# An adaLN block on eight cores: a new head, with modulation columns by one-column matmuls, decays by token, and weights stored by matrix

## The edit

- SA and CA: TensorE multiplies each 128x128 tile of the loaded `w_mod` by one column of silu(c) and adds up in PSUM. Before, ScalarE, GpSimd (SA) and VectorE (CA) scaled and added rows, and TensorE summed them over the partitions.
- The decay rates are made with tokens on the partitions. One transpose in the middle of projection B puts the 96 pairs of chunk and head on the partitions, and one scan makes all running sums, now positive.
- Pair 0's sums are broadcast by one-hot matmuls (`pick`); DRAM serves pairs 1 to 15.
- A block of `w_blocks` holds one matrix per piece (B, X, C, Z), where each piece held one part of the contraction of all four.
- `hT_hi` of parts 2 and 3 is made from PSUM, and a part of `hT_lo` by GpSimd. Also in the second norm.
- The branch of SyncE, ScalarE and VectorE stands earlier in their streams; that of TensorE stands behind pair 0's projections, as before.

```diff
-X_, B_, C_, Z_ = range(4)
+FAR = 1e30
+B_, X_, C_, Z_ = range(4)
 SA, CA, GA, SB, CB, GB = range(6)
...
+        pick = e_hT[0:CH, GB - GA, 0:2 * RC * P].rearrange("p (c n) -> p c n", c=RC)
...
                 sp.dma_start(w_raw[0][:, part], w_blocks[0, :, part]).then_inc(raw_first[k], 16)
             load_out_weights(0)
             load_block(1)
             load_out_weights(1)
-            sp.wait_ge(scan_step, RC)
-            sp.dma_start(cum_rows, cum_r[:]).then_inc(cum_stored, 16)
-            sp.wait_ge(cum_stored, 16)
-            load_cums(0)
+            sp.wait_ge(scan_step, 1)
+            sp.dma_start(cum_rows[:, 0:1], cum_r[0:HEADS, P - 1:P], allow_slow_non_contiguous=True).then_inc(cum_stored, 16)
+            for c in range(OC):
+                sp.dma_start(cum_rows[:, 1 + c * P:1 + (c + 1) * P], cum_r[(c + 1) * HEADS:(c + 2) * HEADS, :])\
+                    .then_inc(cum_stored, 16)
+            sp.wait_ge(cum_stored, 16 * RC)
+            load_cums(1)
             block_split(sp, 0)
             load_block(2)
-            load_cums(1)
             load_mod(GA)
+            sp.wait_ge(ohi_ready, 1)
+            sp.wait_ge(olo_ready, 1)
+            sp.wait_ge(wsums_step, 2)
+            load_out_weights(2)
             def step(cur, nxt):
...
             sp.wait_ge(flag_ready, 1)
             with sp.If(sp.value_load(carry_flag[0:1, 0:1].bitcast(I32)) != 0):
                 carried()
+            block_split(sp, 1)
+            load_block(3)
...
+            hT_low(0, 0, slice(0, ROWS))
             for piece in range(4):
                 split_low(0, piece)
+            split_low(1, 0)
+            decayed_c(0)
+            for piece in range(1, 4):
+                split_low(1, piece)
...
-            def hT_high(n, k, tokens):
+            def hT_high(n, k, bank, vec, tokens):
+                act.wait_ge(modcol_ready, 2 * (n // KT + 1))
                 if n >= KT:
                     act.wait_ge(zT_psum, PAIRS)
-                h_raw_made(act, n)
-                nc.scalar.copy(hT_hi[:, k, tokens], h_raw[:, k, tokens]).then_inc(hhi_ready, 1)
-            def modulate_last(n, bank, vec, tokens):
-                act.wait_ge(modcol_ready, 2 * (n // KT + 1))
-                if n >= KT:
-                    act.wait_ge(hlo_ready, KT)
+                    act.wait_ge(hlo_ready, KT - 1)
+                    act.wait_ge(hlo_pool, 1)
+                if k < 2:
+                    h_raw_made(act, n)
+                    nc.scalar.copy(hT_hi[:, k, tokens], h_raw[:, k, tokens]).then_inc(hhi_ready, 1)
+                    return
                 act.wait_ge(xnT_psum, n + 1)
-                nc.scalar.activation(h_raw[:, KT - 1, tokens], ps[bank][:, 0:tokens.stop], ACT.Identity,
-                                     bias=mod_col[:, vec, KT - 1:KT], scale=mod_col[:, vec + 1, KT - 1:KT])\
-                    .then_inc(hraw_act, 1)
+                nc.scalar.activation(hT_hi[:, k, tokens], ps[bank][:, 0:tokens.stop], ACT.Identity,
+                                     bias=mod_col[:, vec, k:k + 1], scale=mod_col[:, vec + 1, k:k + 1])\
+                    .then_inc(hhi_ready, 1)
             act.wait_ge(cols_loaded, 16)
             nc.scalar.activation(cc[:, 1, :], col[:, COL_COND:COL_COND + KT], ACT.Exp, scale=-1.0)\
                 .then_inc(silu_exp, 1)
             fetch_table(ACT.Sqrt)
-            act.wait_ge(silu_ready, 1)
-            for k in range(KT):
-                if k == 1:
-                    row_std(0, RC)
-                act.wait_ge(wmod_first[SA * KT + k], 16)
-                nc.scalar.activation(w_mod_sb[SA][:, k, :], w_mod_sb[SA][:, k, :], ACT.Copy, scale=cc[:, 3, k:k + 1])\
-                    .then_inc(sa_scaled, 1)
+            row_std(0, RC)
...
+            b_columns(0)
+            act.wait_ge(scan_step, 1)
+            nc.scalar.activation(halo_factor[:, 0:1], cum_r[0:HEADS, P - 1:P], ACT.Exp, bias=ones[0:HEADS, 0:1],
+                                 scale=-1.0).then_inc(factor_ready, 1)
+            x_columns(0)
+            act.wait_ge(cols_psum, 1)
+            nc.scalar.activation(w_end[:].rearrange("p c h -> p (c h)"), ps[6][:, 0:2 * HEADS], ACT.Exp)\
+                .then_inc(wend_ready, 1)
+            act.wait_ge(pick_psum, 1)
+            nc.scalar.activation(e_cum[0][:], ps[5][:, 0:OWN + 1], ACT.Exp, scale=-1.0).then_inc(ecum_ready, 1)
+            out_high(0)
+            decay(0)
+            c_columns(0)
+            split_high(1, 0)
+            split_high(1, 1)
...
-            step(None, 0)
+            earlier()
+            split_high(1, 2)
+            split_high(1, 3)
+            gate_tanh(0)
...
-            for k in range(KT):
-                hT_high(KT + k, k, slice(0, OWN))
+            for k in HIGH_ORDER:
+                hT_high(KT + k, k, 2 + k, 2, slice(0, OWN))
...
+            nc.vector.tensor_scalar(xn[:, RC - 1, :], xin[:, RC - 1, :], mv[:, RC - 1, 0:1], rs[:, 2, RC - 1:RC],
+                                    ALU.subtract, ALU.mult).then_inc(xn_dve_ready, 1)
+            dve.wait_ge(consts_made, 7)
+            for c in range(RC):
+                ins = nc.vector.tensor_copy(pick[:, c, :].rearrange("p (a n) -> p a n", a=2), ident[0:CH, c * HEADS:c * HEADS + 2].unsqueeze(2)
+                                            .to_broadcast([CH, 2, P]))
+            ins.then_inc(pick_made, 1)
             dve.wait_ge(mod_psum, 2)
             nc.vector.tensor_copy(mod_col[:, 0, :], ps[4][:, 0:KT]).then_inc(modcol_ready, 1)
             nc.vector.tensor_scalar(mod_col[:, 1, :], ps[4][:, KT:2 * KT], 1.0, None, ALU.add).then_inc(modcol_ready, 1)
             dve.wait_ge(modcol_ready, 2)
-            for k in range(KT - 1):
+            for k in range(KT):
...
-            dve.wait_ge(ea_ready, 1)
+            dve.wait_ge(ea_psum, 1)
             dve.wait_ge(consts_made, 1)
-            for c in range(RC):
-                part = slice(c * P, (c + 1) * P)
-                nc.vector.tensor_tensor_scan(cum_r[:, part], ones[0:HEADS, :], ea[:, part], 0.0,
-                                             ALU.mult, ALU.subtract).then_inc(scan_step, 1)
-            dve.wait_ge(scan_step, RC)
-            for c in range(2):
-                part, last = slice(c * P, (c + 1) * P), (c + 1) * P - 1
-                ins = nc.vector.tensor_scalar(ea[:, part], cum_r[:, part], cum_r[:, last:last + 1], None, ALU.subtract)
-            ins.then_inc(wend_arg, 1)
+            nc.vector.tensor_tensor_scan(cum_r[:], ones[0:CH, :], ps[7][0:CH, 0:P], 0.0, ALU.mult, ALU.add)\
+                .then_inc(scan_step, 1)
...
-            step(None, 0)
+            dve.wait_ge(pick_psum, 1)
+            decay_args(0, lambda a, part: ps[4][:, a * OWN + part.start:a * OWN + part.stop])
+            dve.wait_ge(carry_psum, 1)
+            nc.vector.tensor_scalar(carry_flag[0:1, 0:1], ps[7][0:1, 3 * P:3 * P + 1],
+                                    col[0:1, COL_VALID + EARLIER:COLS], None, ALU.mult).then_inc(flag_ready, 1)
+            gamma_sum(0)
+            beta_sum(0)
+            out_low(0)
+            earlier()
+            halo_by_token(0)
+            gate_product(0)
...
-            for c in range(RC):
+            def mod_columns(v, k):
+                pe.wait_ge(wmod_first[v * KT + k], 16)
+                for m in range(KT):
+                    ins = nc.tensor.matmul(ps[4][:, v * KT + m:v * KT + m + 1], lhsT=w_mod_sb[v][:, k, m * P:(m + 1) * P],
+                                           rhs=cc[:, 3, k:k + 1], start=v + k + m == 0, stop=True, skip_group_check=True)
+                if k == KT - 1:
+                    ins.then_inc(mod_psum, 1)
+            def first_rows(c):
                 if c < RC - 1:
-                    pe.wait_ge(sa_added, c + 1)
-                    ins = first_columns(SA, w_mod_sb[SA][:, 2 * c, :], c == 0)
-                    if c == RC - 2:
-                        ins.then_inc(mod_psum, 1)
-                pe.wait_ge(xn_ready, c + 1)
+                    pe.wait_ge(xn_ready, c + 1)
+                else:
+                    pe.wait_ge(xn_dve_ready, 1)
                 for k in range(KT):
                     ins = nc.tensor.transpose(ps[k][:, c * P:(c + 1) * P], xn[:, c, k * P:(k + 1) * P], ident[:])
-                    if c == RC - 1:
+                    if c == RC - 2:
                         ins.then_inc(xnT_psum, 1)
-            pe.wait_ge(ca_step, KT)
-            first_columns(CA, ca_sum, False).then_inc(mod_psum, 1)
+            pe.wait_ge(silu_ready, 1)
+            mod_columns(SA, 0)
+            mod_columns(SA, 1)
+            first_rows(0)
...
+            first_rows(1)
+            for k in range(KT):
+                mod_columns(CA, k)
             keep_warm(WARM_COLUMNS, ps[7])
             pe.wait_ge(dec_loaded, 16)
             for k in range(KT):
                 h_raw_made(pe, k)
-                ins = nc.tensor.matmul(ps[6][0:HEADS, 0:ROWS], lhsT=w_dec[:, k, :], rhs=h_raw[:, k, :],
```

(162 more changed lines are left out.)

262 lines of the change are left out of this document (104 added, 158 removed).

## The computation

```python
mod = (silu(c) @ wmod).reshape(1, 6, 1, -1)            # c: 512 values, wmod: 512 x 3072
sa, ca, ga, sb, cb, gb = (mod[:, n] for n in range(6)) # ga, gb: magnitude at least 0.25
h = layernorm(x) * (1 + ca) + sa                       # x: 2048 x 512
x = x + ga * mixer(h)
h = layernorm(x) * (1 + cb) + sb
x = x + gb * ffn(h)                                    # 512 -> 2048, GELU, -> 512

def mixer(h):                                          # 32 heads of 64
    x_t, z, b, c, a_log = split(h @ W_in.T)
    decay = exp(-exp(a_log))                           # by token and head
    # for every token: state = state * decay + x_t outer b;  y = state @ c + x_t * D
    y = layernorm(y * silu(z)) * gamma + beta
    return y @ W_out.T
```

## Baseline

| | before |
|---|---|
| time, median of 3 runs | 307.88 us (304.56 to 308.08) |
| profiled execution | 307.88 us; span of its slowest core 307.9 us (all cores 299.8 to 307.9) |
| TensorE busy | 280.3 us (91%), 2,046 matmul passes |
| VectorE busy | 236.3 us (77%) |
| ScalarE busy | 142.4 us (46%) |
| GpSimd busy | 163.0 us (53%) |
| DMA | 44.13 MB, mean 143 GB/s |

### One profiled run, no edit

One profiled execution on the slowest core, in us unless ns is written; L12 is line 12 of the kernel. 1 busy time (PEld: TensorE's weight loads), 2 busy tenths in 40 slices (PEclk: granted clock), 3 DMA queues, 4 the chain that ended last, 5 costly groups with the idle time before them and its releaser, 6 DMA issues. The chain is left out here.

```text
span 307.9 us, 6376 instructions; the slowest of 8 cores (299.8 to 307.9 us)
## 1 busy us (share of the span) xinstructions
PE 280.3 (91%) x2046; PEld 247.2 (80%) x2046; DVE 236.3 (77%) x469; ACT 142.4 (46%) x312; POOL 163.0 (53%) x154
## 2 busy tenths in 40 slices
PE   7498808999999999999999999999998999986994
PEld 7484807988988888988988988988968898865892
DVE  5648505898898898898898998998988748892834
ACT  3735303454554544644644654555544345432331
POOL 6308302647647648577576577576585205471500
PEclk9858775999999999999999999999997699999798
DMA  7990069796463774542683644861330400617001
GB/s 153 263 285 31 18 203 308 174 260 134 167 190 87 245 218 86 205 145 82 184 279 119 220 131 100 163 195 55 136 139 1 138 0 0 211 64 271 4 0 68
DMA packets 16467, 44.13 MB, mean 143 GB/s; under 512 B 2192, under 2 KB 8752, under 8 KB 12976
## 3 DMA queue, kind: packets, MB, share of 16 engines
q1 hardware_dynamic: 16432, 43.69, 48.0%
HBM read 43.11 MB, written 0.57 MB: 142 GB/s over the span
## 5 line engine op out<-in xcount | busy, mean ns | idle before, releaser
L419 POOL TENSOR_TENSOR w_lo<-w_raw,w_hi 128x512 fp32r<-128x512 f32 x83 | 115.5, 1395 | 74.0 <-ACT w_hi L494 57.9
L1091 PE MATMUL bank<-hT_hi,w_hi 128*128 128x256 f32 x312 | 94.3, 302 | 0.0
L1092 PE MATMUL bank<-hT_lo,w_hi 128*128 128x256 f32 x312 | 89.7, 287 | 0.0
L1093 PE MATMUL bank<-hT_hi,w_lo 128*128 128x256 f32 x312 | 89.6, 287 | 0.0
L1091 PEld LDWEIGHTS bank<-hT_hi,w_hi 128*128 128x128 f32 x312 | 61.1, 196 | 3.7 <-issue 0.2
L1092 PEld LDWEIGHTS bank<-hT_lo,w_hi 128*128 128x128 f32 x312 | 61.3, 196 | 0.7
L1093 PEld LDWEIGHTS bank<-hT_hi,w_lo 128*128 128x128 f32 x312 | 61.1, 196 | 0.0
L494 ACT CAST w_hi<-w_raw 128x512 fp32r<-128x512 f32 x84 | 51.4, 618 | 15.1 <-DMA w_raw<-w_blocks_dram 13.2
L442 POOL TENSOR_TENSOR c_dec<-cT,e_cum 128x256 f32<-128x256 f32 x16 | 10.2, 640 | 45.2 <-ACT cT L599 35.7
L923 DVE SCALAR_TENSOR_TENSOR dec<-cum_b,ncum,causal 128x128 f32<-128x128 f32 x64 | 18.1, 340 | 7.7 <-issue 7.7
L1058 DVE TENSOR_TENSOR y_lo<-y_raw,y_hi 128x256 fp32r<-128x256 f32 x16 | 10.9, 678 | 15.8 <-ACT y_hi L686 15.1
(11 more groups left out here) (183 smaller groups left out, 581.4 us busy)
## 6 DMA issues: line engine op xcount, KB each, us to landing
w_raw<-w_blocks_dram SPq DMA_DIRECT2D x23, 1024.0 KB, 5.9
o_raw<-w_out_dram SPq DMA_DIRECT2D x16, 256.0 KB, 4.4
cum_b<-cum_rows_scratch SPq DMA_DIRECT2D x32, 128.0 KB, 6.4
w_mod_sb<-w_mod_dram SPq DMA_DIRECT2D x4, 1024.0 KB, 7.6
cum_h<-cum_rows_scratch SPq DMA_DIRECT2D x32, 64.2 KB, 6.8
w_mod_sb<-w_mod_dram SPq DMA_DIRECT2D x8, 256.0 KB, 7.8
w_raw<-w_blocks_dram SPq DMA_DIRECT2D x4, 256.0 KB, 13.1
xin<-x_dram SPq DMA_DIRECT2D x3, 256.0 KB, 4.7
```

The costliest lines, as they stand in the source:

```text
L419: nc.gpsimd.tensor_tensor(w_lo[m % 2][:, part], w_raw[m % 2][:, part], w_hi[m % 2][:, part].bitcast(F32), ALU.subtract).then_inc(wlo_pool, 1)
L1091: nc.tensor.matmul(bank, lhsT=hi_l, rhs=hi_r, start=start, stop=False)
L1092: nc.tensor.matmul(bank, lhsT=hi_l, rhs=lo_r, start=False, stop=False)
L1093: return nc.tensor.matmul(bank, lhsT=lo_l, rhs=hi_r, start=False, stop=stop)
```

## Measured

The kernel now needs 2.1% more time.

| | before | after |
|---|---|---|
| time, median | 307.98 us (304.56 to 308.30, 4 runs) | 313.39 us (312.43 to 314.51, 4 runs) |
| ratio | | 1.0213, 95% interval 1.0149 to 1.0277 |
| profiled execution; spans of the cores | 307.88 us; 299.8 to 307.9, mean 302.7 | 312.43 us; 301.5 to 310.6, mean 305.7 |
| matmul passes | 2,046 | 2,115 |

The account below looks back on a forecast made before the run. TensorE was taken to bound the kernel, waiting in the head and busy without a break from 50 us. Terms: +3.7 - 2.3 - 1.5 + 2.2 = +2.1 us, so 310.0 us; range 302 to 315 us.

Parts of the forecast that it names:

- within 2%: Whole kernel: time within 2% of the kernel before, chance 0.60; faster by over 2% and slower had 0.20 each.
- the wait for the scans: Head, TensorE: the 2.31 us wait goes, and with it about 1.5 us of slow projections behind it.
- the round trip through DRAM: Pair 0's broadcasts no longer need it, but TensorE's idle time at its branch was expected to stay.
- Columns: Head: 64 one-column passes for 24; idle time takes about 24 of 40 new ones, other 16 cost 3.7 us.
- the case in which the clock stays up: Head: columns done 1 us behind the last load, head some 5 us shorter, 302 us; faster by over 2%: 0.20.
- Rates and scan: Head: 24 32-column passes cost about the same as eight with 384 (4.94 us); the 2.31 us scan wait goes.
- the one-hot matmuls: Pair 0's broadcasts on TensorE: 14 more passes at 0.16 us, some 2.2 us.
- the slow projections: Projections B and X: slower clock there and a shorter second norm about cancel.
- Second norm: Second norm: shorter, about cancelling the slower clock over projections B and X; no separate size given.
- Branch: TensorE behind pair 0's projections: its branch still comes last, behind Z, so the 8.48 us idle time stays.

## Looking back

### Why the prediction was right in direction and range, and short in size

The forecast was 310.0 us, 302 to 315, within 2% as the likeliest; measured were 313.39 us against 307.98 us, a ratio of 1.0213 (1.0149 to 1.0277), so that "within 2%" is neither confirmed nor refuted. The forecast loss was 2.1 us, the measured one 5.4 us.

**The main cause.** The change makes the modulation columns with 64 one-column passes on TensorE instead of 24, and most of them run at the lower clock at 0.21 us each. With the columns made by scaled rows again, and nothing else undone, the kernel took 311.04 us, 2.4 us less; this is the largest single part of the 5.4 us. With two more parts undone (the second norm's division among the engines and the place of two halo copies) it took 310.09 us, 3.3 us less. The gains that were to pay for the new passes did not come: the slower clock over projections B and X took back what the wait for the scans had cost, and the round trip through DRAM had been hidden behind a branch that the change leaves in place. In the trace of the changed kernel TensorE was done with pair 0's projections at 38.6 us in the mean over the cores, against 38.4 us before; in five other traces of kernels with the new columns it was at 39.5 to 39.8 us.

**Columns: forecast +3.7 us.** The mechanism held, but the term was too large. The 32 passes of CA took 6.83 us at a granted clock of 0.50 to 0.57. On the slowest core the columns were ready at 22.0 us, 1.9 us later than on the slowest core before, and scaled rows instead of the new passes save 2.4 us. The forecast had also named the case in which the clock stays up. On two of eight cores it stayed at 1.00 until 16 us, and there the columns were 2.4 and 1.3 us earlier than on the same cores before; the slowest core decides.

**Rates and scan: forecast no cost for the rates, 3.8 us gained at and behind the wait for the scans, 2.2 us for the one-hot matmuls.** On the slowest cores the rates took 5.17 instead of 4.94 us, the wait of 2.3 us went, the passes behind it ran at the full clock, and the one-hot matmuls took 1.5 us, as the clock had come back just before them. But behind the 24 thin passes projections B and X ran at the lower clock and took 5.4 instead of 3.3 us. From columns ready to the branch it was 18.6 us before and 18.2 us after. The forecast named the slow projections, but set their 2.1 us off against a shorter second norm, which did not come. This is read from the traces; no run has the rates' old matmuls in the changed kernel.

**Second norm: forecast shorter. This step failed.** It is 1.0 us longer on every core, 6.25 instead of 5.25 us. The high parts are earlier, but the low parts are 0.8 us later. VectorE alone had begun them 2.05 us behind the start of the transposes and made all four in 1.43 us. Now it modulates one part more and begins its two at 2.66 us, and they take 1.65 us beside GpSimd's two. With the old division of this norm put back the stretch was 5.25 us again, while the kernel took 313.12 us, too little apart from 313.39 us to show. The Trainium skill, "SBUF — State Buffer", section "SBUF: two separate sides", says that a VectorE operation with two SBUF inputs and a GpSimd operation that reads SBUF lock one shared pair of ports for the whole instruction, so that the loser blocks. The trace agrees: the same subtraction takes 420 ns in the mean with VectorE alone and 860 ns beside GpSimd's. The longer part of the delay, 0.6 of 0.8 us, is still the later start.

**Branch: forecast to stay at 8.5 us.** It stays, and it hides the round trip as forecast, but it grew: 10.1 us on the slowest core, 7.6 us in the mean, against 8.5 and 6.8 us. Without branches the changed kernel took 307.51 us and the kernel before 304.17 us; so the change costs 3.3 us there and 5.4 us with them, and some 2 us hang on the branch. That is a difference of differences with intervals of 0.5% and more, so its size is rough, and it overlaps with the parts above. What makes the idle time long is shown: with the 2.25 MB of weights and the broadcasts of pair 1's sums both held back it was 2.0 to 2.4 us on every core, and on the slowest of the cores with neither held back the instruction queues moved their first packet 5.5 us into it. That this is also what makes it longer than before the change, when the same kinds of loads were under way, is argued and was not tried in the kernel before. The Trainium skill, "Runtime: NRT & Kernel Launch", section "Instruction fetch mechanics", says that the sequencer fetches its instructions by DMA, and that a taken branch to a target outside the two pages at hand stalls until the page has come. The runs agree: instruction packets move in the idle time, and without the branches it is gone.

**Luck in the total.** That 310.0 us came within 3.4 us of the measured time is in part luck: the columns were sized 1 to 2 us too high, while the second norm, counted on to make up for the slow projections' 2.1 us, cost another 1.0 us, and the growth of the idle time at the branch, by 1 to 2 us, was no term at all.

**What stays open.** After the three parts are undone 2.1 us (0.7%) are left. They can lie in the branch, in the slow projections behind the rates' thin passes, in 0.3 us over the 14 steps of the mixer, or in the MLP, which was 1.3 us longer in the mean of the two traces compared; no run parts them.

### What to carry to other kernels

Before a wait is removed, ask what stands beside it: a round trip worth up to 4.1 us gained nothing while TensorE sat 5 to 10 us at a branch, and behind the branch stood the load of block 2. Work of one or 32 columns is not free filling for an idle TensorE: at the lower clock such a pass took 0.21 us, as long as one of 256 columns, and on the slowest core the clock came back 7 us later than it had behind matmuls 384 columns wide. Splitting an elementwise operation with two SBUF inputs between VectorE and GpSimd should be priced from a row in which both run, not from one in which either is alone, and with the time at which both can begin.

### What the runs showed of the hardware

- A branch over code that is not run took 2.0 to 2.4 us of TensorE's time when next to nothing but instructions was being loaded, and up to 10.7 us beside weight loads and broadcasts (that one in the kernel with the second norm put back). Packets of the instruction queues move in that time.
- A float32 pass at the granted clock of 0.50 took 0.21 us with 1 column (6.83 us for 32), 0.22 us with 32 columns (5.17 us for 24) and 0.21 us with 256 columns (projections B and X).
- Busy time alone does not bring the clock back: TensorE was busy without a break from 12 to 32 us, with one-column passes, 32-column passes and then projections, at a granted clock of 0.57, 0.50 and 0.50.
- The clock fell in the same stretch (12 to 16 us) after an idle time of 4 us (before) and after one of 0.65 us (changed kernel, slowest core); on cores 4 and 6 of the changed kernel, with the same passes, it fell after 16 us.
- A float32 subtraction of 128x256 elements in SBUF took 420 ns on VectorE alone and 860 ns while GpSimd did the same one beside it, which took GpSimd 0.8 us each.
